# Spreading eta and the bias by TensorE, with fewer warm-up calls and a new order of all engines

## The edit

Eta is loaded as a single value and the bias as a single row, both on SyncE's queue right behind chunk 0. TensorE spreads both over the partitions with two one-column matmuls into `ps_down`, and VectorE reads them there. Eight warm-up calls stand where eleven were. The lists of calls of all engines but SyncE are in a new order. The order has some 1,000 changed lines; shown are the parts at the start and near the end.

```diff
-        eta_col = sb("eta_col", [P, 1])
+        eta_one = sb("eta_one", [1, 1])
+        b_row = sb("b_row", [1, D])
+        ones = sb("ones", [1, P])
-        b_col = sb("b_col", [P, 1])
...
             load_x(0)
-            sp.dma_start(b_col[:], bkv[0, D:2 * D].rearrange("(p o) -> p o", o=1)).then_inc(attn_params_loaded, 16)
+            sp.dma_start(eta_one[:], eta).then_inc(eta_loaded, 16)
+            sp.dma_start(b_row[:], bkv[:, D:2 * D]).then_inc(eta_loaded, 16)
             for u in range(3, 6):
                 load_x(u)
...
# ScalarE
-            act.dma_start(eta_col[:], eta.partition_broadcast(P)).then_inc(eta_loaded, 16)
             act.dma_start(w_rows[0][:], w0).then_inc(attn_params_loaded, 16)
             act.dma_start(w_rows[1][:], wkv[D:2 * D, :]).then_inc(attn_params_loaded, 16)
...
+            evict_xt(0)
             scale_masks()
-            evict_xt(0)
             sum_weights()
             evict_xt(1)
-            shift_weights()
             write_xn(2)
             evict_nsq(0)
-            copy_ut()
+            shift_weights()
+            evict_xt(2)
...
             take_y(15, 0)
+            silu_tile(13, 0)
+            evict_e(15, 1)
             square_ffn(12)
-            evict_e(15, 1)
-            silu_tile(13, 0)
             silu_tile(13, 1)
...
# VectorE
+            v.memset(ones[:], 1.0).then_inc(consts, 1)
...
             def scale_eta():
-                dve.wait_ge(eta_loaded, 16)
-                v.tensor_scalar(neg_c[:], eta_col[:], -2.0 / (BATCH * D), None, ALU.mult).then_inc(c_scaled, 1)
+                dve.wait_ge(spread_psum, 1)
+                v.tensor_scalar(neg_c[:], ps_down[:, 0, 0:1], -2.0 / (BATCH * D), None, ALU.mult).then_inc(c_scaled, 1)
+                v.tensor_scalar(b_spread[:], ps_down[:, 1, 0:1], BIAS_SCALE, None, ALU.mult).then_inc(b_scaled, 1)
...
             negated_means(1)
-            scale_eta()
             write_first_xn(0)
             x_stats(2)
+            scale_eta()
+            x_mean_var(2)
             write_first_xn(1)
-            x_mean_var(2)
...
# TensorE
+            def spread_params():
+
+                pe.wait_ge(consts, 6)
+                pe.wait_ge(eta_loaded, 2 * 16)
+                mm(ps_down[:, 0, 0:1], ones[:], eta_one[:], start=True, stop=True)
+                mm(ps_down[:, 1, 0:1], b_row[:], ones[:, 0:1], start=True, stop=True).then_inc(spread_psum, 1)
...
             pe.wait_ge(warm_done, 1)
-            keep_warm(11)
+            keep_warm(8)
+            spread_params()
             x_transposed(0)
             keep_warm(1)
+            gram(0)
             x_transposed(1)
-            gram(0)
             keep_warm(1)
+            n_squared(0)
             gram(1)
             keep_warm(1)
-            setup(0)
-            n_squared(0)
-            setup(1)
-            n_squared(1)
             x_transposed(2)
             t_first(0)
+            n_squared(1)
+            setup(0)
+            gram(2)
             t_first(1)
-            gram(2)
             t_second(0)
-            t_second(1)
             ffn_weights(0)
+            setup(1)
...
+            down(12, 0)
             chain_e(15, 0)
-            down(12, 0)
+            down(12, 1)
             chain_u(15, 0)
             add_wv(15, 0)
-            down(12, 1)
+            gate_up(13, 0)
             chain_e(15, 1)
-            gate_up(13, 0)
             gate_up(13, 1)
```

More of the change, by code:

```diff
@@ L376, in _ @@
             i_plus_nt(4)
+            shift_xn(4)
             rstd_of_x(6)
             inverse_root(0, 2)
-            shift_xn(4)
-            rstd_of_x(7)
-            inverse_root(0, 3)
             shift_xn(5)
             i_plus_nt(5)
+            inverse_root(0, 3)
+            rstd_of_x(7)
+            shift_xn(6)
+            i_plus_nt(6)
+            shift_xn(7)
+            inverse_root(1, 2)
             rstd_of_x(8)
-            inverse_root(1, 2)
-            shift_xn(6)
-            shift_xn(7)
@@ L413, in _ @@
-            inverse_root(2, 4)
             inverse_root(6, 2)
             i_plus_nt(10)
-            rstd_of_x(15)
[L417 to L421, removed]
+            shift_xn(12)
+            inverse_root(2, 4)
+            inverse_root(5, 3)
+            shift_xn(13)
+            inverse_root(7, 2)
+            i_plus_nt(11)
+            inverse_root(6, 3)
+            inverse_root(3, 4)
@@ L673, in _ @@
-            silu_tile(3, 0)
-            evict_e(6, 0)
-            silu_tile(3, 1)
+            write_xn(11)
+            evict_nsq(8)
+            evict_kt(7)
+            evict_e(5, 1)
+            silu_tile(2, 0)
+            square_x2(3)
+            silu_tile(2, 1)
+            evict_xt(9)
+            take_y(5, 0)
+            write_xn(12)
+            evict_q(8)
+            silu_tile(2, 2)
+            evict_e(6, 0)
+            square_ffn(1)
+            evict_x3hi(3)
             evict_nsq(9)
@@ L677, in _ @@
             take_y(5, 1)
-            evict_q(8)
+            evict_kt(8)
             evict_xt(10)
-            write_xn(12)
+            silu_tile(3, 0)
+            silu_tile(3, 1)
+            evict_e(6, 1)
+            square_x2(4)
+            take_y(6, 0)
+            write_xn(13)
             silu_tile(3, 2)
+            evict_e(7, 0)
+            take_y(6, 1)
+            evict_q(9)
+            evict_nsq(10)
             evict_x3hi(4)
-            take_y(6, 0)
-            evict_e(6, 1)
@@ L685, in _ @@
-            square_x2(5)
[L686 to L691, removed]
+            evict_xt(11)
+            evict_e(7, 1)
+            square_ffn(2)
+            evict_kt(9)
+            take_y(7, 0)
+            silu_tile(4, 0)
+            square_x2(5)
             silu_tile(4, 1)
-            evict_q(9)
-            take_y(6, 1)
+            evict_e(8, 0)
+            take_y(7, 1)
@@ L695, in _ @@
+            evict_nsq(11)
+            evict_q(10)
             silu_tile(4, 2)
-            evict_xt(11)
+            square_x2(6)
+            evict_xt(12)
+            evict_x3hi(5)
+            evict_e(8, 1)
             write_xn(14)
[L698 to L702, removed]
+            square_ffn(3)
+            evict_kt(10)
             silu_tile(5, 0)
-            square_ffn(3)
-            take_y(7, 1)
+            take_y(8, 0)
@@ L706, in _ @@
+            take_y(8, 1)
             silu_tile(5, 1)
[L707 to L710, removed]
+            square_x2(7)
             silu_tile(5, 2)
+            evict_x3hi(6)
+            evict_nsq(12)
+            evict_e(9, 0)
+            evict_q(11)
             write_xn(15)
[L713 to L717, removed]
             silu_tile(6, 0)
@@ L753, in _ @@
             silu_tile(8, 2)
-            evict_q(13)
-            evict_xt(15)
-            take_y(11, 0)
[L757 to L762, removed]
+            evict_x3hi(9)
+            square_x2(10)
+            evict_kt(13)
+            square_ffn(7)
+            silu_tile(9, 0)
+            evict_e(11, 1)
+            take_y(11, 0)
+            take_y(11, 1)
+            silu_tile(9, 1)
@@ L763, in _ @@
+            evict_nsq(15)
             evict_e(12, 0)
-            silu_tile(9, 1)
-            take_y(11, 1)
+            silu_tile(9, 2)
             evict_q(14)
+            evict_x3hi(10)
+            square_x2(11)
+            evict_xt(16)
             square_ffn(8)
+            silu_tile(10, 0)
             evict_e(12, 1)
+            evict_kt(14)
             take_y(12, 0)
[L770 to L774, removed]
+            silu_tile(10, 1)
@@ L789, in _ @@
             silu_tile(11, 1)
+            evict_e(13, 1)
+            take_y(13, 0)
             evict_nsq(16)
+            silu_tile(11, 2)
             evict_kt(15)
-            silu_tile(11, 2)
+            evict_x3hi(12)
+            square_ffn(10)
             take_y(13, 1)
             evict_e(14, 0)
-            evict_x3hi(12)
+            silu_tile(12, 0)
+            silu_tile(12, 1)
+            evict_q(16)
             square_x2(13)
-            evict_q(16)
             square_ffn(11)
@@ L1025, in _ @@
             first_product(2)
-            x_mean_var(6)
-            write_m(3)
-            write_n(4)
-            update_u(0, 0)
-            write_m(4)
-            negated_means(6)
+            write_m(3)
+            second_product(1)
+            write_n(4)
+            write_m(4)
+            update_u(0, 0)
+            x_stats(7)
+            x_mean_var(6)
+            x_mean_var(7)
             second_product(2)
             add_eps(6)
-            x_stats(7)
+            negated_means(6)
@@ L1052, in _ @@
-            write_n(5)
-            write_xn3(0)
-            add_eps(8)
-            update_u(1, 1)
-            negated_means(8)
-            x_stats(12)
-            pad_down()
-            x_stats(13)
-            first_product(5)
-            update_u(2, 0)
-            write_x3lo(0)
+            first_product(3)
+            update_u(0, 1)
+            write_m(5)
+            write_n(5)
```

(360 more changed lines are left out.)

445 lines of the change are left out of this document (177 added, 268 removed).

## The program it belongs to

```python
def attn(x, W0, Wkv, bkv, eta):              # x: 16 x 256 x 128, already normalised
    v = einsum('bsd,ed->bse', x, Wkv[d:, :]) + bkv[d:]
    scale = 2.0 / (b * d)
    def step(W, inp):                        # a scan over 256 positions
        xt, vt = inp
        y = xt @ W.T
        err = y - vt
        gW = scale * (err.T @ xt)
        return (W - eta * gW, y)
    _, ys = lax.scan(step, W0, (swapaxes(x, 0, 1), swapaxes(v, 0, 1)))
    return swapaxes(ys, 0, 1)

def ffn(x, w_gate, w_up, w_down):            # int32 weights, scale 1/127; 128 -> 384 -> 128
    gate, up = x @ wg.T, x @ wu.T
    return (silu(gate) * up) @ wd.T

x = x + layernorm(attn(layernorm(x), ...))
x = x + layernorm(ffn(layernorm(x), ...))
```

## Baseline

| what | value |
|---|---|
| time, median of 3 runs | 125.97 us (125.84 to 125.99) |
| profiled execution, its own time | 126.02 us |
| its span in the trace | 124.3 us |
| TensorE matmul busy | 118.3 us (95%), 1066 |
| TensorE weight load busy | 116.2 us (93%) |
| VectorE busy | 96.5 us (78%), 396 |
| ScalarE busy | 100.1 us (81%), 434 |
| GpSimd busy | 72.4 us (58%), 128 |
| granted TensorE clock, mean | 0.995 |

### Its profile

One profiled execution on the slowest core, in us unless ns is written; L12 is line 12 of the kernel. 1 busy time (PEld: TensorE's weight loads), 2 busy tenths in 40 slices (PEclk: granted clock), 3 DMA queues, 4 the chain that ended last, 5 costly groups with the idle time before them and its releaser, 6 DMA issues.

```text
span 124.3 us, 3655 instructions
## 1 busy us (share of the span) xinstructions
PE 118.3 (95%) x1066; PEld 116.2 (93%) x1066; DVE 96.5 (78%) x396; ACT 100.1 (81%) x434; POOL 72.4 (58%) x128
## 2 busy tenths in 40 slices
PE   6999999999999999999999999999999999999960
PEld 6988999999999999999999999999999999888950
DVE  1798899989999788686898579685877787776940
ACT  0699889999998989999887788887688878897740
POOL 6768958887598449755646169614364434274260
PEclk9999999999999999999999999999999999999998
DMA  1574333200000101001010101000100101101112
GB/s 28 157 221 140 100 101 102 71 5 3 0 3 0 26 21 45 0 11 37 0 28 22 42 0 47 3 21 21 47 21 21 42 5 45 27 15 35 29 48 63
DMA packets 10066, 5.14 MB, mean 41 GB/s; under 512 B 928, under 2 KB 10016, under 8 KB 10048
## 3 DMA queue, kind: packets, MB, share of 16 engines
q1 hardware_dynamic: 9112, 4.46, 13.0%
q10 hardware_dynamic: 840, 0.33, 1.0%
q0 software_dynamic: 96, 0.13, 0.3%
HBM read 2.82 MB, written 2.10 MB: 40 GB/s over the span
## 4 chain that ended last, share of the span: by engine, by line
PE 88%; DMA 3%; ACT 2%; ACTq 2%; DVE 1%; issue 1%; POOLq 0%; POOL 0%
PE ps_down L1363 16%; PE ps_ffn L1346 9%; PE ps_ffn L1348 8%; PE ps_y L1308 6%; PE ps_chain L1316 6%; PE ps_y L1320 6%; PE ps_tgn L1380 5%; PE ps_pq L1418 5%; PE ps_tgn L1387 5%; PE ps_pq L1396 4%; PE ps_ffn L1431 3%; PE ps_pq L1410 3%; PE ps_pq L1403 3%; DMA w_rows<-L_attn_Wkv_dram 3%; PE ps_tgn L1374 3%; ACTq L571 1%
## 5 line engine op out<-in xcount | busy, mean ns | idle before, releaser
L339 POOL TENSOR_TENSOR rstd<-meansq,neg_half 128x2 f32<-128x2 f32 (+1 forms) x52 | 35.2, 680 | 41.9 <-ACT squares L472 41.4
L1363 PE MATMUL ps_down<-downT,h 128*128 128x128 f32 x174 | 24.0, 276 | 0.0
L1363 PEld LDWEIGHTS ps_down<-downT,h 128*128 128x128 f32 x174 | 21.6, 192 | 0.4 <-DVE X L976 0.3
L885 DVE SCALAR_TENSOR_TENSOR h<-ps_ffn,silu 128x256 f32<-128x256 f32 x45 | 18.6, 416 | 3.7 <-ACT silu L477 3.5
L477 ACT ACTIVATE silu<-ps_ffn 128x256 f32<-128x256 f32 x45 | 17.1, 385 | 3.6 <-PE ps_ffn L1348 2.6
L1346 PE MATMUL ps_ffn<-x3hi,gateT 128*128 128x256 f32 x45 | 15.8, 352 | 0.2 <-DVE h L885 0.2
L880 DVE SCALAR_TENSOR_TENSOR UT<-ps_chain,neg_c,UT 128x128 f32<-128x128 f32 x31 | 10.7, 346 | 5.5 <-PE ps_chain L1316 4.9
L355 POOL TENSOR_SCALAR xs<-xn 128x256 f32<-128x256 f32 (+1 forms) x17 | 14.0, 829 | 0.3 <-DVE xn L918 0.3
L498 ACT ACTIVATE xn<-X,shift,rstd 128x128 f32<-128x128 f32 x30 | 13.1, 492 | 0.0
L345 POOL TENSOR_TENSOR rstd<-var,neg_half 128x2 f32<-128x2 f32 (+1 forms) x17 | 12.1, 710 | 1.8 <-DVE var L905 1.6
L1308 PE MATMUL ps_y<-UT,TT 128*128 128x128 f32 x64 | 12.8, 282 | 0.0
(11 more groups left out here) (157 smaller groups left out, 347.3 us busy)
## 6 DMA issues: line engine op xcount, KB each, us to landing
out_dram<-X SPq DMA_DIRECT2D x30, 64.0 KB
X<-L_attn_x_dram SPq DMA_DIRECT2D x29, 64.0 KB
gate_i<-L_ffn_w_gate_dram SPq DMA_DIRECT2D x1, 192.0 KB, 3.3
up_i<-L_ffn_w_up_dram SPq DMA_DIRECT2D x1, 192.0 KB, 3.4
down_i<-L_ffn_w_down_dram SPq DMA_DIRECT2D x1, 192.0 KB, 3.5
X<-L_attn_x_dram POOLq DMA_DIRECT2D x2, 64.0 KB, 3.1
out_dram<-X ACTq DMA_DIRECT2D x2, 64.0 KB
X<-L_attn_x_dram ACTq DMA_DIRECT2D x1, 64.0 KB
```

The source lines that it names most:

```text
L339: g.tensor_tensor(rstd[i][:, cols], meansq[i][:, cols], neg_half[:, js], ALU.pow).then_inc(rstd_done[i], 1)
L885: v.scalar_tensor_tensor(out=h[ffn_buffer(c)][t][:], in0=tile_bank(c, t)[:, GC:2 * GC, :], scalar=QSCALE * QSCALE * SQRT_D, in1=silu[ffn_b ...
L1363: last = mm(down_rows(c, j), h[ffn_buffer(c)][t][:, j, :], downT[:, t, :], start=(t == 0), stop=(t == HT - 1))
```

## On the chip

Slower: a run takes 0.61% more time than it did.

The changed kernel is slower: 126.91 us (median of 22 executions, 125.95 to 128.5) against 126.05 us (125.81 to 126.42) for the kernel before. The ratio is 1.0061, with a 95% interval from 1.0046 to 1.0076. The times of the changed kernel lie in two groups: four executions took 125.95 to 126.04 us and most took 126.64 to 127.26 us; the reason belongs to the explanation. The profiled execution took 126.91 us with a span of 125.0 us.

The account below looks back on a forecast made before the run. The prediction took TensorE to bound the kernel and summed 0.4 us (first transpose), 0.2 us (masks and weights) and 0.4 us (end) to a gain of 1.0 us, forecasting 124.9 us, range 124.1 to 126.1 us.

Parts of the forecast that it names:

- TensorE bounds the kernel, so time is won by starting it sooner: Whole kernel: TensorE is busy for all 20.00 us from 20 to 40 us; only an earlier start or filled gaps pay.
- The first transpose comes 0.4 us earlier: Start: eta's scaling moves behind xn on VectorE, so TensorE's first transpose can come about 0.4 us earlier.
- one column wide: Start: the spread's two matmuls are one column wide; the total of useful matmuls stays.
- The masks behind XT, and one issue fewer ahead of the weights, win 0.2 us more: Start: ScalarE evicts XT before scaling the masks, one issue fewer precedes the weights; an estimated 0.2 us more.
- Fewer warm-up calls only remove a hold on TensorE: Start: three calls fewer (six matmuls) end the warm-ups about 1.4 us earlier, so they no longer hold the first transpose.
- The rival: Start: TensorE idles before the first transpose, twenty more matmuls keep 0.23 us, 2.5 us lost, 127.4 us; slower 0.15.
- SiLU and E ahead of the squares, and denser filling, win 0.4 us near the end: Near the end: a SiLU and E run before four squares of 0.63 us; with denser filling, an estimated 0.4 us.

## Review

### Why the prediction was wrong

**The main cause.** The change took 126.91 us against 126.05 us, where 1.0 us of gain was forecast. TensorE stays too long at its lower rate. Its step between matmuls, 0.21 us at the start, falls to 0.11 us at 7.05 us in the traced execution of the kernel before and only at 9.3 us in that of the changed kernel. Before the fall, the kernel before ran 22 warm-up matmuls back to back; the changed kernel ran 16, then four one-column matmuls, then single matmuls with gaps. With one warm-up call more and nothing else altered, a traced execution had the fall at 4.2 us, the first step of the chain at 13.21 us instead of 14.03 us, the last down-projections at 118.29 us instead of 119.21 us, and a span of 124.1 us instead of 125.0 us. So the late fall costs 0.8 us at the start and 0.9 us at the end, about as much as the change lost. Without it the kernel is about as fast as the kernel before, whose last down-projections start at 118.45 us: with nine calls the median is 125.98 us, against 125.89 us. Eight calls instead of eleven, alone in the kernel before, cost 1.06% (0.79% to 1.33%); in the traced execution, the fastest of four, the fall came at 9.45 us, and the first step of the chain and the last down-projections came 0.52 and 0.54 us later.

The moment of the fall isn't fixed by the number of calls. Up to 4.2 us the kernels with eight and with nine calls do the same on TensorE, and still it fell at 4.2 us in one trace and at 9.3 us in another. With the new order, eight calls and no spread it fell at 5.8 us in one execution (126.47 us), and with eleven calls ahead of the spread at 10.65 us in the slowest of six (128.13 us). To judge by the times, what differs is how often it comes late: all 22 executions of the kernel before took 125.81 to 126.42 us, while four of 22 of the changed kernel took 126.0 us, and seven of ten with nine calls took 126.4 us or less. Only one execution of each was traced, so the share of late falls isn't shown. What decides the moment, and whether the spread's matmuls delay it, stays open; the fall at 9.45 us came without a spread. The Trainium skill, page "TensorE: Matmul & The Clock Gate", section "Part 1: The HAM clock gate (the "warmup" mystery)", says that the array runs at half rate until activity releases it, and that the moment varies from run to run because the monitor does not start with the kernel. The traces agree that the rate doubles (0.21 and 0.11 us) and that the moment varies (4.2 to 10.65 us over all kernels); no run here shows why it varies.

**The second cause.** The new order by itself is slower. With the loads of before and eleven warm-up calls it took 126.29 us against 125.89 us, 0.24% (0.12% to 0.36%), about 0.3 us. The first step of the chain and the last down-projections lie 104.70 us apart in the trace of the kernel before (13.75 to 118.45 us), and 104.72 us with eight calls. In the new order they lie 105.01 us apart with the loads of before, 105.08 us in the kernel with nine calls, and 105.18 us in the changed kernel (14.03 to 119.21 us). So 0.3 to 0.5 us are added behind the start, and this eats most of what the start can win: the kernel with nine calls is 0.54 us ahead of the kernel before at the first step and 0.16 us ahead at the last down-projections. The changed kernel with its late fall is 0.28 us behind at the first and 0.76 us behind at the second. The chain doesn't tell where it is lost, since the order moves other work between its steps: counted from the first step, that of chunk 15 comes 3.50 us earlier in the changed kernel than in the kernel before, and that of chunk 27 comes 2.87 us later. Which calls of the new lists cost it stays open. Two attempts at the end of the lists, ScalarE's squares alone and the whole stretch of three engines put back, gained nothing (spans of 124.2 to 124.6 us, and mostly 124.3 to 124.6 us, against 124.2 to 124.8 us for the new order).

**The steps of the prediction, one by one.**

- *TensorE bounds the kernel, so time is won by starting it sooner.* Right, and it is what made the late fall so dear: a start that is 0.82 us later ended 0.92 us later. That a new order of a full engine's calls would not itself cost time had no reason given, and it cost 0.3 to 0.5 us.
- *The first transpose comes 0.4 us earlier.* It came 0.21 us earlier (5.71 against 5.92 us). The chunk was ready as forecast (written from 5.02 us), but the spread, set aside as "one column wide", held TensorE from 4.78 to 5.71 us: a one-column matmul has the step of a full one, 0.21 to 0.23 us. Where the step had fallen before the spread (the kernel with nine calls), the transpose came at 5.42 us, 0.50 us earlier.
- *The masks behind XT, and one issue fewer ahead of the weights, win 0.2 us more.* No run measures this term by itself. With the early fall the first step of the chain came 0.54 us earlier (13.21 against 13.75 us), near the 0.6 us forecast for the whole start. The lighter loads seem to have a part in it that was not forecast: VectorE starts the statistics of chunks 2 and 3 at 5.28 us in the changed kernel, without a wait, while in the four traces of the new order with the loads of before it waits 0.16 to 0.57 us for the transfer of these chunks and starts at 5.53 to 5.96 us.
- *Fewer warm-up calls only remove a hold on TensorE.* This is the step that failed most. The prediction saw 0.23 us per warm-up matmul and 0.105 us later, and so had what it needed; it counted the calls as pure cost, put their effect on the rate at nothing in its sum, and left it to its rival, the way to a slower result. The runs showed a price of 0.8 us at the first step of the chain and 0.9 us at the end. (The sixteen matmuls also ended 1.27 us earlier than the 22, not 1.4 us: the step is 0.21 us.)
- *The rival: with fewer calls the matmuls stay slow for twenty more, 2.5 us lost, 127.4 us.* The mechanism is the one that happened. The price was too high: 0.9 us, not 2.5 us. Between 4.2 and 9.3 us the changed kernel does start twenty matmuls, but with the early fall TensorE is busy for only 4.99 of the 6 us from 4 to 10 us, since many of them wait for other engines anyway. The rival should have had a far greater chance than 0.15 and a smaller price.
- *SiLU and E ahead of the squares, and denser filling, win 0.4 us near the end.* The stretch that this was to shorten is 0.07 us shorter, and not by the swap: from the last add of chunk 30 to the down-projection of pair 13 it took 3.68 us before, 3.61 us after, and 3.55 us in the new order with the squares back in front. The longest wait moved from SiLU's product to the result behind the squares. Shortening the wait that a trace names only helps up to the next one, which here lay almost at the same time. Nor was the end filled more densely: 123 matmuls from 100 to 115 us, where 124 were.

### What to carry to other kernels

Warm-up matmuls are not only a filler: before any are taken away, look in the trace at when the step between matmuls falls, in several executions if there are any, and price the case that it falls late by the matmuls that then stand on the critical path. When work is laid at the start of an engine's list, count its step from start to start, not its columns. And when a long list of calls is reordered, compare the distance between two marks (here the first chain step and the last down-projection), which separates what the start did from what the order did.

### What was not expected of the hardware

- The time at which TensorE's step falls from 0.21 to 0.11 us ranged from 4.2 to 10.65 us over these traces, and at 4.2 us the work up to then was the same as in a kernel where it fell at 9.3 us.
- A matmul of one column and one row of weights lets the next one start no sooner than one of 128 columns: at the low rate 0.21 to 0.23 us from start to start (4.78, 5.01, 5.22, 5.44 us) against 0.21 us, at the high rate 0.11 to 0.13 us (4.72, 4.85, 4.96, 5.08 us) against 0.11 us.
